# Reordering the slice softmax of two feed-forward layers so that pieces of it run one step earlier

### What is the reference?

```python
x = x + _L0_ffn_ref(_layernorm(x, axis=-1), ...)
...
x = x + _L1_ffn_ref(_layernorm(x, axis=-1), ...)

# in both blocks, for every token and head:
#   sw = softmax((xm @ W_slice + b_slice) / temp)      64 weights per token
#   tokens of a slice = sw-weighted sums of the projected tokens, divided by the sum of sw
# layer 0 mixes the slice tokens with a bidirectional scan (hydra): softplus time steps,
#   a convolution of 3 taps with silu, decays, a gate, an rms norm
# layer 1 mixes them with attention over the 64 slices
# both return them to the tokens by sw, project to 128 features and add a bias
```

### What was edited?

The loop of both stages now speaks of n = i + 1, m = i + 2 and p = i + 3. Tiles 0, 1 and 2 of the softmax of step m run late in step i; only tile 3 of step n is left for step i. The layer norm and the turn are prepared for step p. The token sums move from PSUM banks 2 and 0 to banks 0 and 1, which puts a wait for the exponentials ahead of them. In layer 0 VectorE's softplus chain has layer norm statistics, moments and a sum of the softmax between its links, the fcD product moves from bank 7 to bank 6, and the bank of the output changes in both stages. The sum of the work is the same. The diff is cut to the helper functions, the loops of both stages and the new softplus functions; the lists follow in the order TensorE, ScalarE, VectorE of layer 1, then TensorE, ScalarE, softplus and VectorE of layer 0, and past the first one the removed lines, which stand in the kernel above, are left out.

```diff
@@ -622,7 +622,9 @@
 
     nc, PS = core.nc, core.PS
     if n:
-        pe.wait_ge(s["st_ready"], n)
+        pe.wait_ge(s["xnT_ready"], n)
+    if n >= 2:
+        pe.wait_ge(s["st_ready"], n - 1)
     for t in range(G4):
         pe.wait_ge(s["xn_ready"], G4 * n + t + 1)
         last = nc.tensor.transpose(PS[:, 2, t * PT:(t + 1) * PT], core.xn_all[:, n % 2, t, :], core.ident[:, :])
@@ -686,8 +688,9 @@
 
     nc, PS = core.nc, core.PS
     pe.wait_ge(s["sw_ready"], G4 * n + NT * (b + 1))
+    pe.wait_ge(s["exp_done"], G4 * n + NT + b + 1)
     for j in range(NT):
-        last = nc.tensor.matmul(PS[:, 2 - 2 * b, :], core.xn_all[:, n % 2, NT * b + j, :], a.sw[:, NT * b + j, :],
+        last = nc.tensor.matmul(PS[:, b, :], core.xn_all[:, n % 2, NT * b + j, :], a.sw[:, NT * b + j, :],
                                 start=(j == 0), stop=(j == NT - 1))
     last.then_inc(s["tt_psum"], 1)
 
@@ -696,15 +699,17 @@
 
     nc, PS = core.nc, core.PS
     act.wait_ge(s["tt_psum"], PAIR * n + b + 1)
-    nc.scalar.activation(a.tt[:, b, :], PS[:, 2 - 2 * b, :], ACT.Copy).then_inc(s["tt_ready"], 1)
+    nc.scalar.activation(a.tt[:, b, :], PS[:, b, :], ACT.Copy).then_inc(s["tt_ready"], 1)
 
...
-                    n = i + 1
-                    more = n < STEPS
+                    n, m, p = i + 1, i + 2, i + 3
                     turned(i)
-                    if more:
-                        logits_tensor(core, pe, s, a, n, 0)
+                    if n < STEPS:
+                        logits_tensor(core, pe, s, a, n, 3)
                     heads(i)
-                    if more:
-                        logits_tensor(core, pe, s, a, n, 1)
+                    if n < STEPS:
+                        token_sums_tensor(core, pe, s, a, n, 0)
                     scores(i)
-                    if more:
-                        logits_tensor(core, pe, s, a, n, 2)
-                        token_sums_tensor(core, pe, s, a, n, 0)
-                        logits_tensor(core, pe, s, a, n, 3)
+                    if n < STEPS:
+                        token_sums_tensor(core, pe, s, a, n, 1)
+                        turned_weights_tensor(core, pe, s, a, n, 0)
+                        slice_tokens_tensor(core, pe, s, a, n)
                     turned_attention(i, 0)
                     turned_attention(i, 1)
-                    if more:
-                        token_sums_tensor(core, pe, s, a, n, 1)
+                    if n < STEPS:
+                        for t in range(1, G4):
+                            turned_weights_tensor(core, pe, s, a, n, t)
                     attended(i)
-                    if more:
-                        slice_tokens_tensor(core, pe, s, a, n)
+                    if p < STEPS:
+                        slices_turn_tensor(core, pe, s, p)
+                    if m < STEPS:
+                        logits_tensor(core, pe, s, a, m, 0)
+                        logits_tensor(core, pe, s, a, m, 1)
                     projected_tensor(core, pe, s, a, i, osT, P_BANKS)
-                    if more:
-                        for t in range(G4):
-                            turned_weights_tensor(core, pe, s, a, n, t)
+                    if m < STEPS:
+                        logits_tensor(core, pe, s, a, m, 2)
                     returned_tensor(core, pe, s, a, i, OUT_BANK)
-                    if i + 2 < STEPS:
-                        slices_turn_tensor(core, pe, s, i + 2)
...
+                    n, m, p = i + 1, i + 2, i + 3
                     act.wait_ge(s["stT_psum"], i + 1)
                     nc.scalar.activation(stT[:, :, :].rearrange("p k r -> p (k r)"), PS[:, 3, :], ACT.Copy)\
                         .then_inc(s["stT_ready"], 1)
+                    act.wait_ge(s["qk_psum"], 2 * i + 1)
+                    nc.scalar.activation(qkT[:, 0, :, :].rearrange("p k r -> p (k r)"), PS[:, 4, :], ACT.Copy, scale=SCALE)\
+                        .then_inc(s["qk_ready"], 1)
+                    if n < STEPS:
+                        exponentials_scalar(core, act, s, a, n, 3)
+                    act.wait_ge(s["v_psum"], i + 1)
+                    nc.scalar.activation(v[:, :], PS[:, 6, :], ACT.Copy)\
+                        .then_inc(s["v_ready"], 1)
+                    if n < STEPS:
+                        token_sums_scalar(core, act, s, a, n, 0)
                     attention(i, 0)
+                    if n < STEPS:
+                        token_sums_scalar(core, act, s, a, n, 1)
                     attention(i, 1)
+                    if n < STEPS:
+                        turned_weights_scalar(core, act, s, a, n, 0)
                     act.wait_ge(s["attnT_psum"], 2 * i + 1)
                     nc.scalar.activation(atT[:, 0, :, :].rearrange("p k r -> p (k r)"), PS[:, 4, :], ACT.Copy)\
                         .then_inc(s["attnT_ready"], 1)
+                    if n < STEPS:
+                        for t in range(1, G4):
+                            turned_weights_scalar(core, act, s, a, n, t)
                     act.wait_ge(s["os_psum"], i + 1)
                     nc.scalar.activation(osT[:, :, :].rearrange("p k r -> p (k r)"), PS[:, 6, :], ACT.Copy)\
                         .then_inc(s["os_ready"], 1)
+                    if p < STEPS:
+                        slices_turn_scalar(core, act, s, p)
+                    if m < STEPS:
+                        exponentials_scalar(core, act, s, a, m, 0)
                     projected_copy(core, act, nc.scalar.copy, s, a, i, 0, P_BANKS)
+                    if m < STEPS:
+                        exponentials_scalar(core, act, s, a, m, 1)
+                        exponentials_scalar(core, act, s, a, m, 2)
...
+                    n, m, p = i + 1, i + 2, i + 3
+                    if n < STEPS:
+                        largest_vector(core, dve, s, a, n, 3)
                     dve.wait_ge(s["qk_psum"], 2 * (i + 1))
                     nc.vector.tensor_copy(qkT[:, 1, :, :].rearrange("p k r -> p (k r)"), PS[:, 5, :])\
                         .then_inc(s["qk_ready"], 1)
+                    if p < STEPS:
+                        slices_norm_vector(core, dve, s, p)
+                    if n < STEPS:
+                        normalise_vector(core, dve, s, a, n, 3)
                     masked(i)
+                    biased_vector(core, dve, s, a, i)
                     attention(i, 0)
                     attention(i, 1)
+                    if n < STEPS:
+                        slice_tokens_vector(core, dve, s, a, n)
                     dve.wait_ge(s["attnT_psum"], 2 * (i + 1))
                     nc.vector.tensor_copy(atT[:, 1, :, :].rearrange("p k r -> p (k r)"), PS[:, 5, :])\
                         .then_inc(s["attnT_ready"], 1)
+                    if p < STEPS:
+                        slices_scale_vector(core, dve, s, p)
+                    if m < STEPS:
+                        largest_vector(core, dve, s, a, m, 0)
+                        largest_vector(core, dve, s, a, m, 1)
                     projected_copy(core, dve, nc.vector.tensor_copy, s, a, i, 1, P_BANKS)
+                    if m < STEPS:
+                        normalise_vector(core, dve, s, a, m, 0)
+                        largest_vector(core, dve, s, a, m, 2)
+                        normalise_vector(core, dve, s, a, m, 1)
                     returned_vector(core, dve, s, a, i, OUT_BANK)
+                    if m < STEPS:
+                        normalise_vector(core, dve, s, a, m, 2)
 
 
...
+                    n, m, p = i + 1, i + 2, i + 3
                     turned(i)
+                    if n < STEPS:
+                        logits_tensor(core, pe, s, a, n, 3)
                     steps_in(i)
                     streams_in(i)
+                    if n < STEPS:
+                        token_sums_tensor(core, pe, s, a, n, 0)
+                    decays(i, 0)
+                    if n < STEPS:
+                        token_sums_tensor(core, pe, s, a, n, 1)
+                    decays(i, 1)
+                    if n < STEPS:
+                        slice_tokens_tensor(core, pe, s, a, n)
+                    streams_out(i)
+                    if n < STEPS:
+                        turned_weights_tensor(core, pe, s, a, n, 0)
                     gate_in(i)
                     scanned(i)
+                    if n < STEPS:
+                        for t in range(1, G4):
                             turned_weights_tensor(core, pe, s, a, n, t)
+                    if m < STEPS:
+                        logits_tensor(core, pe, s, a, m, 0)
+                        logits_tensor(core, pe, s, a, m, 1)
+                    if p < STEPS:
+                        slices_turn_tensor(core, pe, s, p)
                     gated_turned(i)
                     mixed_out(i)
+                    if m < STEPS:
+                        logits_tensor(core, pe, s, a, m, 2)
                     projected_tensor(core, pe, s, a, i, osT, P_BANKS)
```

(151 more changed lines are left out.)

183 lines of the change are left out of this document (32 added, 151 removed).

### What did one profiled run look like?

The page is one execution under the profiler, slowest core; times in us unless marked ns, Lnnn a source line. Parts: engine busy times, 40 slices in busy tenths (PEclk is TensorE's granted clock), DMA queues, the critical chain, the costliest instruction groups (busy, mean ns, idle before and its releaser), DMA issues. The chain is left out here.

```text
span 6064.7 us, 86065 instructions
## 1 busy us (share of the span) xinstructions
PE 4369.1 (72%) x25938; PEld 3308.7 (55%) x25938; DVE 3898.8 (64%) x18572; ACT 1855.4 (31%) x4781; POOL 725.8 (12%) x955
## 2 busy tenths in 40 slices
PE   6968888877677779988888888888881010466675
PEld 5746566555454568776666666656561010344564
DVE  7945655543556544548888788878788999444223
ACT  4623333322444434542222223233230000022232
POOL 1000000001000000001111011000001000037232
PEclk9968899889899889989999999989995565798898
DMA  1010000000000010000000000000000000001456
GB/s 33 1 32 1 1 1 1 1 3 8 1 1 1 1 44 1 1 1 1 2 1 1 2 1 1 1 1 1 1 1 0 0 1 0 1 20 50 132 167 190
DMA packets 84825, 107.55 MB, mean 18 GB/s; under 512 B 13064, under 2 KB 64912, under 8 KB 84368
## 3 DMA queue, kind: packets, MB, share of 16 engines
q1 hardware_dynamic: 75152, 82.89, 4.7%
q0 software_dynamic: 9216, 19.19, 0.9%
HBM read 78.68 MB, written 23.37 MB: 17 GB/s over the span
## 5 line engine op out<-in xcount | busy, mean ns | idle before, releaser
L2045 PE MATMUL PS<-xnT,l2f_w 128*128 128x512 f32 x1024 | 559.5, 673 | 0.0
L2050 PE MATMUL PS<-l2f_w,l2f_hT 128*128 128x128 f32 x4096 | 537.0, 287 | 7.0 <-DVE l2f_acc L2201 7.0
L2119 ACT ACTIVATE l2f_hT<-PS,l2f_b 128x512 f32<-128x512 f32 x512 | 351.3, 686 | 570.6 <-PE PS L2045 550.2
L2050 PEld LDWEIGHTS PS<-l2f_w,l2f_hT 128*128 128x128 f32 x4096 | 497.7, 199 | 7.4 <-issue 7.4
L3000 POOL TENSOR_TENSOR hh_scalars<-hh_scalars,hh_half 128x1 f32<-128x1 f32 x256 | 170.3, 665 | 1456.9 <-DVE hh_scalars L3011 1456.9
L1753 PE MATMUL PS<-l2g_hT,l2g_wih 128*128 128x128 f32 (+3 forms) x1152 | 304.6, 416 | 11.7 <-DVE l2g_hT L1889 11.7
L2045 PEld LDWEIGHTS PS<-xnT,l2f_w 128*128 128x128 f32 x1024 | 192.0, 209 | 140.1 <-issue 140.1
L1753 PEld LDWEIGHTS PS<-l2g_hT,l2g_wih 128*128 128x128 f32 x1152 | 220.0, 198 | 62.4 <-DVE l2g_hT L1889 19.8
L1809 ACT ACTIVATE l2g_gates<-PS,l2g_bias 128x128 f32<-128x128 f32 (+3 forms) x576 | 202.0, 423 | 157.6 <-PE PS L1759 120.3
L2974 PEld LDWEIGHTS PS<-ident,hh_v 128*128 128x128 f32 x768 | 114.9, 202 | 216.7 <-DVE hh_v L3027 202.6
L2974 PE MATMUL PS<-ident,hh_v 128*128 128x128 f32 x768 | 152.0, 310 | 96.6 <-DVE hh_v L3027 95.6
(11 more groups left out here) (690 smaller groups left out, 10998.6 us busy)
## 6 DMA issues: line engine op xcount, KB each, us to landing
l3f_pk<-L_ffn_pack_dram SPq DMA_DIRECT2D x71, 580.0 KB, 3.9
l3f_xs<-routed_rows SPq DMA_DIRECT2D x71, 132.0 KB, 2.2
l3f_yb<-routed_y SPq DMA_DIRECT2D x32, 256.0 KB, 4.4
l2f_w<-L_ffn_W_dram SPq DMA_DIRECT2D x16, 256.0 KB
out_dram<-x_resident SPq DMA_DIRECT2D x16, 256.0 KB, 4.4
l0f_inw<-L_ffn_hy_in_w_T_dram SPq DMA_DIRECT2D x1, 2336.0 KB, 8.4
routed_y<-l3f_y,l3f_slot POOLq DMA_INDIRECT x142, 3.7
routed_rows<-l3f_rows,l3f_at POOLq DMA_INDIRECT x128, 2.3
```

The lines of the kernel that those rows point to most:

```text
L2045: nc.tensor.matmul(PS[:, 2 + k, :], w1[:, e, k * PT:(k + 1) * PT], core.xnT[:, :], start=True, stop=True).then_inc(s["h_psum"], 1)
L2050: last = nc.tensor.matmul(PS[:, e_bank(e), t * PT:(t + 1) * PT], hT[:, e % 2, k, t * PT:(t + 1) * PT], w2[:, e, k, :], start=(k == 0), sto ...
L2119: nc.scalar.activation(hT[:, e % 2, k, :], PS[:, 2 + k, :], ACT.Gelu, bias=b1[:, e, k:k + 1]).then_inc(s["gelu_done"], 1)
```

### How long did it take before?

| what | value |
|---|---|
| measured time, median of 3 | 6085.54 us |
| profiled execution: its time / its span | 6066.38 us / 6064.7 us |
| busy over the span: TensorE / VectorE / ScalarE | 72% / 64% / 31% |
| layer 0, 700 to 1200 us: two starts of the same logits, one step apart | 852.78 and 907.35 us |
| layer 1, 1600 to 2100 us: two starts of the same token sums, one step apart | 1824.07 and 1860.60 us |
| layer 1, 1800 to 1900 us: busy TensorE / VectorE / ScalarE, granted clock | 74.76 / 57.15 / 49.32 us, 0.93 |

### Faster or slower?

Faster: a run takes 3.4% less time than it did.

The changed kernel takes 5880.94 us (median of 4 runs, 5876.84 to 5887.55), the kernel before in the same comparison 6088.75 us (6083.45 to 6100.45). The ratio is 0.9657, with a 95% interval of 0.9639 to 0.9676: faster by 3.4%. The profiled execution after took 5884.81 us (span 5883.1 us), 181.6 us less than the span before; the profiled execution before ran some 22 us under its own median, so the profiles show a little less than the medians do.

What follows compares the result with a forecast made beforehand. TensorE's list was taken to bound both stages, lengthened only by waits for same-step softmax results. 6085.5 less 115 (layer 1) less 22 (layer 0) plus 7 (lead-ins) gave 5955 us, range 5870 to 6040 us.

Steps and rivals of the forecast that it cites:

- the waits at the token sums: Layer 1: TensorE's token sums wait 4.13 and 3.62 us a step for normalised softmax weights; the change should remove this.
- slow matmuls: Four 512-column matmuls slowed after waits: layer 1 2.5 us a step in all; layer 0 about 1.5 us expected to go.
- about 3.5 us of short waits: Layer 1, per step: waits expected to stay, at the copied token sums, the slice tokens and the projected copies.
- 115 us in all: Layer 1: steps fall to about 29 us, 7.5 us less, given as 115 us over 15 steps.
- the step of 36.5 us: Layer 1's step before the change, said to hold 9.1 us of waits and 2.5 us of slow matmuls.
- 22 us predicted: Layer 0's whole gain, put at 1.5 us a step after new waits and a longer softplus chain.
- the old waits of 3.00 and 2.24 us: Layer 0: TensorE's waits for softmax results of the same step, expected to go with the change.
- two new ones: Layer 0: waits of about 2 us each, from exponentials ahead of ScalarE's copies for output mixing and the projected copy.
- The interleaved softplus chain: Layer 0: statistics inside VectorE's softplus chain lengthen it by some 2 us, mostly behind the input matmuls.
- The longer lead-ins of the two stages: Start of both stages: the longer lead-in costs about 7 us in all.

### Why the prediction held, and which of its terms were mis-sized

**The main cause.** The kernel became 208 us faster (6088.75 to 5880.94 us) because TensorE, which sets the length of a step in both stages, no longer stands at softmax results of its own step, and runs less at 1.2 GHz. After the change it was busy for 356 of the 394 us of 15 steps in layer 1, and for 659 of 766 in layer 0. With layer 1's change alone the kernel took 5957.65 us against 6097.56, two thirds of the gain: TensorE's idle time in 15 steps of layer 1 fell from 144 to 38 us and its mean granted clock rose from 0.93 to 1.00. The other third is layer 0's. The moves of PSUM banks and the earlier layer norm came along in both stages and were not tested alone.

**Layer 1 was read rightly, and mis-sized.** The prediction said that the waits at the token sums (4.13 and 3.62 us) and the slow matmuls behind them would go, that about 3.5 us of short waits would stay, and that a step would fall to about 29 us, 115 us in all. The steps fell from 35.8 to 26.2 us, 143 us in all. TensorE's idle time in a step fell by 7.1 us (9.6 to 2.5) where the forecast had 5.6, and its busy time by 2.4 where it left 1.9 for the slow matmuls. The waits that stay make 2.4 us a step, the longest of them 1.5 us, and the mean granted clock of the stretch is 1.00. Two slips of the forecast are smaller: 15 steps of 7.5 us make 112.5 us and not 115, and the step of 36.5 us was one of two lengths that alternated, 35.15 and 36.5 us.

**That freeing the token sums is not enough is shown.** With the old order and token sums that read a constant, so that nothing holds them, the step fell only to 32.4 us: TensorE waited 64.0 us at the turned attention instead of 108.5 at the token sums, because VectorE's list still had the next step's softmax between the parts of the attention. With the tiles a step ahead, the waits for the attention came to 3.5 us in 13 steps.

**Layer 0 was the term that failed most: 22 us predicted, 89 measured.** Two things were right: the old waits of 3.00 and 2.24 us went, and two new ones came at the places named, 2.49 us ahead of the output mixing and 1.58 ahead of the returning product, where about 2 us each were forecast. With a tile's exponentials moved behind the copy that the mixing waits for, the first fell to 0.84 us and the kernel took 5860.43 us, so that place was right; the second was not tested alone. What failed were two sizes. The step of 54.57 us was read from one stretch of the trace and taken for all, and the slow matmuls were put at 1.5 us a step. The mean step before was 57.0 us, with single steps up to 59.8, which is 2.4 of the 4.5 us a step that the forecast missed. The slow matmuls were the larger price: added up over 15 steps before, TensorE's rows took 95 us longer than as many rows of the shortest time seen for the same product, over 6 us a step, and 44 us after. The scan's product shows it, in a step of 54.57 and in one of 59.15 us of the kernel before, at a granted clock of 1.00 and of 0.50:

```profile
1032.13 3.76 PE L1268 MATMUL PS<-l0f_xdt,l0f_decay 128*128 128x64 f32 x32 [1.15 <-DVE l0f_decay L1482]
...
1086.70 7.06 PE L1268 MATMUL PS<-l0f_xdt,l0f_decay 128*128 128x64 f32 x32 [1.19 <-DVE l0f_decay L1482]
```

TensorE's busy time in 15 steps fell by 56 us with the same matmuls, its idle time by 33 us. So most of layer 0's gain is clock.

**The interleaved softplus chain brings nothing by itself.** The prediction took it for 2 us more of chain, mostly hidden behind TensorE's input products. From the chain's first link to VectorE's half of the spread it measured 3.68 us interleaved and 3.22 in one piece, so 0.5 us more. With the chain in one piece the kernel took 5926.73 us, 46 us more, which looked as if the chain were worth half of layer 0's gain. With GpSimd's half of the spread also put ahead of the layer norm's powers it took 5882.37 us, level with the change. The 46 us were the wait of GpSimd for statistics that now came late, its collision with the convolution (3.21 instead of 1.61 us) and the slow matmuls behind the longer wait of TensorE (2.87 instead of 1.34 us). Interleaved, VectorE saves about as much as it loses in a collision of its own: the same work from the chain's first link to the convolution takes 7.13 us interleaved and 6.96 us in one piece (707.72 to 714.85 and 762.50 to 769.46 us), although the last multiplication of the softmax takes 2.38 us in the first and 0.69 in the second.

**The longer lead-ins of the two stages were 7 us in the sum, and took some 35.** Layer 0's first step came 18.4 us later. The stretch between the end of layer 0 and layer 1's first step grew by 17.1 us (228.4 to 245.5); with layer 1's change alone it was 244.4 us, so nearly all of it is layer 1's lead-in. Layer 0's last step lost 1.8 us more. Another 13.1 us lie in the later layers and are within what their unchanged code varies by, 3938 to 3956 us. The errors partly cancel, and that is luck: 28 and 67 us more gained in the two stages than forecast, 43 us more lost outside them, and 26 us by which the medians differ more than the two profiles, 78 us in all. So the time came out 74 us under the forecast of 5955, which started from a median of the kernel before 3 us lower, and inside the range by 11 us.

### What carries over to other kernels?

A wait that leaves TensorE's list pays out only in part as long as the engine that made it keeps its order: with the token sums free, a step gained 3.4 of the 9.5 us. Look for the next consumer in that engine's list. Read the length of a step over the whole stage and not from one stretch, since the same matmuls at half clock can add 3 us or more in one step and nothing in the next. When work is moved on one engine, look at what a third engine, here GpSimd, then runs beside.

### What did the runs show of the hardware that was not expected?

Waits well under 3 us were followed by half clock in some steps and not in others: the same mixing behind the same 2.49 us wait took 3.84 and 6.65 us in neighbouring steps, at a granted clock of 1.00 and of 0.50 to 0.57. The two steps were not alike up to that wait: in the second the gate's product, some 18 us earlier, already took 5.11 us instead of 3.60, at a granted clock of 0.70. With the wait cut to 0.84 us the mixing ran fast, and the gate's product took 3.60, 4.86 or 5.98 us, so the slow stretch moved and did not end.

GpSimd's spread slows some VectorE operations beside it and not others. The multiplication of the softmax took 2.38 us where it began at 712.54 us inside a GpSimd spread that lasted from 711.45 to 714.39, and 0.69 us without one; the layer norm statistics took 0.87 us beside a spread and 0.86 us without. GpSimd's spread itself took 2.94 us where it began beside VectorE's half, and 1.89 us where it began behind it. The rows of the kernel after, VectorE and GpSimd:

```profile
712.54 2.38 DVE L1495 TENSOR_TENSOR l0f_sw<-l0f_sw,l0f_rsum 128x512 f32<-128x512 f32 x1
...
711.45 2.94 POOL L1202 TENSOR_TENSOR l0f_spread<-l0f_above,l0f_av 128x1024 f32<-128x1024 f32 x1
```

The Trainium skill, page "SBUF — State Buffer", section "SBUF: two separate sides", says that VectorE and GpSimd share one pair of ports as an exclusive lock: a VectorE operation with two inputs from SBUF needs it against a GpSimd operation that reads SBUF, and whichever starts first holds it for its whole length. The trace agrees: the multiplication has two such inputs, began inside the spread, and ended at 714.92 us, 0.53 us behind it, which is near the 0.69 us that it takes alone.
